# A gated delta-rule layer pipelined over eight batches: two program orders changed, on TensorE and on VectorE

### What does this kernel compute?

```python
# delta attention, per batch; h = layernorm(x), 4 heads of 32, chunks of 32 tokens
q, k, v = (short_conv(h @ W, conv) for each)          # 4 taps, times its sigmoid
beta, gamma = sigmoid(h @ Wb), sigmoid(h @ Wgamma)
q, k = l2norm(mix * rotary(q) + (1 - mix) * q), ...   # k the same
T = eye + A                                           # A from the triangular elimination of each chunk
u, w = T @ (v * beta), T @ (k * beta)
def step(S, (qi, ki, ui, wi, g)):                     # the scan over 16 chunks
    u_t = ui - wi @ S
    o_i = qi @ S + tril(qi @ ki.T) @ u_t
    return g * S + ki.T @ u_t, o_i
core = rmsnorm(o) @ Wo
frac = rmsnorm(2*h + sum_i(shift(h, 2**i) * c0[i] + h * c1[i]))   # the mixer, 4 dilations
x = x + layernorm(core + sigmoid(h @ gate_w + gate_b) * frac)
# SwiGLU
z = layernorm(x)
x = x + layernorm((silu(z @ Wg.T) * (z @ Wu.T)) @ Wd.T)           # its last + is the closing addition
```

### What was edited?

On TensorE the second scan product of a slot (even step) comes behind the turned tiles, the output's turn, the second norm's variance and the mixer's variance of that slot; before, it came ahead of them (of the second norm's variance too). On VectorE the mixer goes from slot 10, ahead of the even step, to slot 11, behind the first tile's gate; the second norm's variance read and roots stay in slot 61 (13 of the period) but go from ahead of the even step to behind it; the closing addition goes from slot `down_slot + 5` to `down_slot + 8` (from 9 to 12 of the period) for all batches but the last, and the store with it. No operation is added or taken away.

```diff
+    finish_slot = lambda b: down_slot(b) + (5 if b == B - 1 else 8)
...
                 for b in due(n, 4):
                     spread(b)
+                for t in range(NT):
+                    for b in due(n, TILE_SLOT[t]):
+                        turn_tile(b, t)
+                for b in due(n, 58):
+                    turn_y(b)
+                for b in due(n, 60):
+                    d_variance(b)
+                for b in due(n, 15):
+                    frac_variance(b)
                 for k in range(7):
                     for b in due(n, 42 + k):
                         scan(b, 2 * k + 2)
-                for b in due(n, 15):
-                    frac_variance(b)
                 for j in range(3):
                     for b in due(n, (5, 6, 8)[j]):
                         project(b, j)
-                for t in range(NT):
-                    for b in due(n, TILE_SLOT[t]):
-                        turn_tile(b, t)
...
-                for b in due(n, 58):
-                    turn_y(b)
                 for b in due(n, 59):
                     d_centre(b, 0)
-                for b in due(n, 60):
-                    d_variance(b)
...
-                for b in due_by(n, lambda b: down_slot(b) + 6):
+                for b in due_by(n, lambda b: finish_slot(b) + 1):
                     d_store(b)
...
                     for b in due_by(n, slot):
-                        d_see(b, i)
-                        roots(vd, rd, td, s.d_root)
+                        if i == 1:
+                            d_see(b, i)
+                            roots(vd, rd, td, s.d_root)
...
-                for b in due_by(n, lambda b: down_slot(b) + 5):
+                for b in due_by(n, finish_slot):
                     d_finish(b)
...
-                for b in due(n, 10):
-                    mixer(b)
                 for k in range(7):
                     for b in due(n, 42 + k):
                         step(b, 2 * k + 2)
...
                 for t in range(NT):
                     for b in due(n, TILE_SLOT[t] + 1):
                         gate(b, t)
+                for b in due(n, 11):
+                    mixer(b)
+                for b in due(n, 61):
+                    d_see(b, 0)
+                    roots(vd, rd, td, s.d_root)
```

### What does the profiler show before the change?

The page is one execution under the profiler, slowest core; times in us unless marked ns, Lnnn a source line. Parts: engine busy times, 40 slices in busy tenths (PEclk is TensorE's granted clock), DMA queues, the critical chain, the costliest instruction groups (busy, mean ns, idle before and its releaser), DMA issues. The chain is left out here.

```text
span 2072.2 us, 43715 instructions
## 1 busy us (share of the span) xinstructions
PE 1686.5 (81%) x17498; PEld 922.3 (45%) x17498; DVE 1400.6 (68%) x2818; ACT 964.6 (47%) x1664; POOL 765.1 (37%) x896
## 2 busy tenths in 40 slices
PE   4789999988678999999999999855568787887665
PEld 2222222222335555555555555533355555655442
DVE  3787787771388788878888887526656766675343
ACT  1377777786135566666666665512122222222111
POOL 2111111100155555555455555201765435444400
PEclk9999999998589999999999999975556675677666
DMA  6222222200012111111111111001010110011000
GB/s 196 63 62 63 63 63 62 63 2 1 11 24 47 29 29 34 29 29 29 34 30 44 37 24 24 11 1 44 21 32 17 33 27 17 22 33 28 17 7 10
DMA packets 89592, 73.25 MB, mean 35 GB/s; under 512 B 59696, under 2 KB 76208, under 8 KB 88368
## 3 DMA queue, kind: packets, MB, share of 16 engines
q1 hardware_dynamic: 87088, 66.27, 13.9%
q10 hardware_dynamic: 2304, 4.20, 0.6%
HBM read 28.11 MB, written 18.87 MB: 23 GB/s over the span
## 5 line engine op out<-in xcount | busy, mean ns | idle before, releaser
L662 DVE TENSOR_REDUCE a_negm<-ps 128x2 f32<-128x1024 f32 x256 | 310.2, 1224 | 97.7 <-PE ps L263 93.2
L489 ACT ACTIVATE a_prob<-ps 128x512 f32<-128x512 f32 x512 | 279.3, 600 | 110.1 <-PE ps L283 106.5
L1263 POOL TENSOR_TENSOR b_prob<-b_prob,b_rden 128x1024 f32<-128x1024 f32 x64 | 121.4, 1897 | 252.1 <-DVE b_rden L1346 252.1
L263 PE MATMUL ps<-a_kst,a_qst 48*128 48x512 bf16 x512 | 164.7, 421 | 28.2 <-DMA a_kst<-a_spill 16.2
L1256 POOL TENSOR_TENSOR b_rot<-b_rot,b_swap 128x1024 f32<-128x1024 f32 x64 | 150.7, 2355 | 92.0 <-DVE b_swap L1316 92.0
L283 PE MATMUL ps<-a_qst,a_kst 51*128 51x512 bf16 x512 | 167.9, 401 | 13.6 <-ACT a_prob L489 9.6
L307 PE MATMUL ps<-a_prob,a_va 128*32 128x512 f32 x1024 | 144.1, 636 | 1.7
L1309 DVE TENSOR_TENSOR b_rot<-ps,b_direct 128x512 f32<-128x512 f32 x128 | 87.9, 686 | 82.6 <-ACT b_sq L1122 81.9
L1250 POOL TENSOR_TENSOR b_rot<-b_rot,b_root 128x1024 f32<-128x1024 f32 x64 | 121.9, 1904 | 53.1 <-DVE b_root_t L1294 53.1
L2180 POOL TENSOR_TENSOR c_rank<-c_own_a,c_own_u 128x126 f32<-128x126 f32 (+22 forms) x248 | 99.7, 402 | 81.6 <-DMA c_own_a<-c_a_rows 63.9
L868 PE MATMUL ps<-b_wqkv,b_h_in 128*128 128x512 f32 x256 | 126.6, 619 | 1.6 <-ACT b_v L1133 1.6
(11 more groups left out here) (323 smaller groups left out, 3822.3 us busy)
## 6 DMA issues: line engine op xcount, KB each, us to landing
b_past<-b_v SPq DMA_DIRECT2D x16, 512.0 KB, 4.3
a_spill<-a_parts SPq DMA_DIRECT2D x48, 128.0 KB, 2.4
a_qst<-a_spill SPq DMA_DIRECT2D x32, 192.0 KB, 3.6
a_kst<-a_spill SPq DMA_DIRECT2D x32, 192.0 KB, 4.4
b_past<-b_v SPq DMA_DIRECT2D x16, 384.0 KB, 5.8
c_own_a<-c_a_rows SPq DMA_DIRECT2D x16, 256.0 KB, 4.0
a_spill<-a_parts SPq DMA_DIRECT2D x16, 192.0 KB, 2.9
a_spill<-a_parts SPq DMA_DIRECT2D x48, 64.0 KB, 2.1
```

What stands on the lines that cost most here:

```text
L263: return pe.matmul(ps[:, SC + 2 * (i % 2) + a, :], qst[stack, b % 2, p, tile(qt)], kst[stack, b % 2, p, :], start=True, stop=True)
L489: act.activation(prob[:, q % 3, 2 * (i % 2) + a, :], ps[:, EX + a, :], ACT.Exp).then_inc(s.exp_done.sem, 1)
L662: up(s.maxed, dve.tensor_reduce(negm[:, b % 2, u % NT, :, u // NT], ps[:, lo:lo + 2, :], AX.X, ALU.max, negate=True))
L1263: up(s.weighted, pool.tensor_tensor(part, part, rden[:, n % 2, :].unsqueeze(2).to_broadcast([P, H1, P]), ALU.mult))
```

### What were the times without the change?

| what | value |
|---|---|
| median of 3 runs | 2079.08 us |
| the profiled execution's own time | 2074.18 us |
| its span | 2072.2 us |
| TensorE matmul busy | 1686.5 us (81%) |
| VectorE busy | 1400.6 us (68%) |
| ScalarE busy | 964.6 us (47%) |
| GpSimd busy | 765.1 us (37%) |
| in 1673.60 to 1745.06 us, one period: TensorE / VectorE busy | 57.81 / 47.99 us |
| granted TensorE clock in that period | 0.67 |

### Faster or slower?

New time over old: 0.9966, so close to no change.

The kernel takes 2068.52 us after the change, against 2076.7 us before it in the same comparison: a ratio of 0.9966, 95% interval 0.995 to 0.9983. By the ratio that is 7 us (3.5 to 10) faster; the two medians differ by 8.2 us. The predicted time was 2066 us, the range 2049 to 2081 us.

What follows compares the result with a forecast made beforehand. TensorE was taken to set the pace, busy 57.8 of 71 us a period. Covered waits of 3.5 us less 1.5 us left 2 us in six periods, 12 us, plus 1 us for the clock: 2066 us, range 2049 to 2081 us.

Steps and rivals of the forecast that it cites:

- The gain in slots 10 to 15: TensorE's waits in the scan's slots: 3.5 us covered a period, 1.5 us taken back, 2 us left.
- covered waits: TensorE's waits for VectorE's additions: 0.80 us in slot 10, 1.42 in slot 11, 0.31 each in slots 12 to 15.
- 1.5 us that come back: Waits kept or new: boundaries of slots, the variance's wait for ScalarE, roots in slot 14, closing addition delaying slot 12's step.
- the 1.42 us wait: Slot 11: the wait goes, as mixer (3.22 us) and closing addition (0.69 us) no longer precede steps in slots 9 and 10.
- the roots kept a wait: Slot 14: the roots still hold a step, now of the even product, so 1.64 us stays.
- the variance's wait for ScalarE: Second norm's variance loses one scan pair's cover and waits about 0.6 us more than its 0.27 us.
- The first periods I count as even: The first periods, which have no scan, neither gain nor lose; the tail, without tiles, likewise.
- Six periods at 2 us: The six periods from 1532 to 1958 us each gain 2 us, 12 us in all.
- allowed for the clock: A busier TensorE may keep the higher clock longer: 1 us gained.
- the outcome held likeliest: Whole kernel faster by over 0.5%, chance 0.56; within 0.5% had 0.33, slower 0.11.
- The 0.69 us of the closing addition: VectorE's closing addition no longer stands ahead of a step; with the mixer's move this removes slot 11's 1.42 us wait.
- The way to the slower side: Mixer and closing addition hold slot 12's step and variance's chain 2 us more a period than freed: 2091 us; slower 0.11.

### Why was the prediction right, and where its sum was not?

**The main cause.** The kernel became 0.34% faster (interval 0.17 to 0.5%) because two of the four moves together take the mixer off the scan's path. With TensorE's new order and the mixer's move alone, roots and closing addition in their old places, the time is 0.9972 of before; with all four moves 0.9966. Either of the two by itself gives nothing that can be measured in the time: TensorE's order alone 0.9996, the mixer's move alone 1.0002, everything but the mixer's move 0.9997. Everything but TensorE's order gave 0.9982, with an interval (0.9963 to 1.0) that excludes neither no gain nor the whole of it. TensorE's waits, which repeat within some 0.3 us from scan to scan, separate them: between the scan's first product and SwiGLU's gate product behind it they sum to 5.8 us a period before, 5.5 us with TensorE's order alone, 5.3 us with the mixer's move alone, 5.1 us with everything but TensorE's order, 4.2 us with the two and 3.7 us after the change. Alone the two save 0.3 and 0.5 us, together 1.6 us.

The mixer holds VectorE for 3.7 to 3.9 us in the steady periods. In slot 10, ahead of the addition to the slot's second product, it makes the scan's third product wait 1.42 us (1.52 and 1.81 us in the two runs with TensorE's new order). Moved to slot 11, it makes the addition to the first product of slot 12, the scan's fifth, late instead. With TensorE's old order the sixth product then waits 1.39 us; with the new order the second norm's variance, 1.87 us that do not depend on the scan, stands ahead of the sixth product, and it waits 0 us. So the late addition needs the independent matmuls between the pair, and they need the mixer out of the slot before.

**The gain in slots 10 to 15: right.** The prediction summed 3.5 us of covered waits less 1.5 us that come back, 2 us a period. From the scan's first product to the next centring product it is 26.1 us before and 24.1 us after, in the mean of three periods. The parts were right too: the 1.42 us wait became 0.31 us, the roots kept a wait (1.64 us, then 1.68 us), and the variance's wait for ScalarE grew by 0.64 us, for which 0.6 us had been taken.

**"The first periods I count as even": wrong.** Three periods lose 1.3, 1.5 and 0.5 us. In the first two there is no scan, and VectorE before the change ran the mixer while TensorE turned tiles and ScalarE took their sigmoids. Behind the first tile's gate (VectorE's multiplication after a tile is turned), the mixer stands ahead of the second tile's gate, and the fourth tile's turn waits 2.91 us for it. With the mixer of the first two batches put back, those periods took 32.3 and 39.1 us, as before (32.2 and 39.2). What costs the third its 0.5 us no run isolates.

**Six periods at 2 us: mis-sized, and by luck the errors nearly cancelled.** The six had been counted to 1958 us, but before the change the last centring product starts at 1814.25 us. Only four full periods gained, 1.9 to 3.8 us each, 11.8 us in all. In slots 10 to 15 those four gained 8.15 us, 2 us each as forecast. The other 3.7 us lie in the slots between, where none of the covered waits stands; one microsecond had been allowed for the clock. Two of those stretches, 45.2 and 45.5 us before, were 43.95 us each after, with TensorE's clock at the higher level for the whole centring product instead of part or none of it; whether that comes from the change is open. What follows the last centring product, with the last two of the six, gained 1.5 us instead of 4 us. Less the 3.3 us of the first periods, the last two sub-layers became 10.0 us shorter in the profiles. The medians fell by 8.2 us, to 2068.52 us; 13 us had been forecast, from 2079.08 us to 2066 us. So the range held, but the gain is about half to two thirds of the one summed, and the outcome held likeliest, faster by over 0.5% (chance 0.56), did not come: 0.34% lies in the class within 0.5% (0.33).

**The closing addition and the roots: little.** The 0.69 us of the closing addition out of slot 9 was counted together with the mixer as what takes away the 1.42 us wait. By itself it does not: with the closing addition moved and the mixer back in slot 10, that wait is 1.81 us. What its move gives, with the two main moves in place, is 0.5 us of waits a period: the first tile's turn no longer waits 0.70 us for a convolution that stood behind the closing addition, and 0.25 us comes back ahead of the output's turn. The roots' move gives nothing: 2.01 us of wait in their old place, 0.31 and 1.68 us in the new. Put back together, the two cost 0.2 us a period (68.2 us instead of 68.0 us) and leave the time at 0.9972 instead of 0.9966, inside each other's interval.

**The way to the slower side.** A price of 2 us a period for the mixer in slot 12 was named. It exists, 1.39 us, but only with TensorE's old order.

### What carries over to other kernels?

When a long operation holds a short one in a serial chain between two engines, ask not only where it would be off the chain, but what the other engine has to do during it: here the same operation of 3.7 to 3.9 us made the chain wait 1.4 us in either slot until 1.87 us of independent matmuls stood ahead of the product that needs the late addition. An order chosen for the steady periods should be read in the filling periods too, where what it was meant to cover does not run; a condition on the batch index brought the first two periods back (32.3 and 39.1 us) and left slots 10 to 15 at 24.1 us, though the whole was not shown to be faster for it. And when unchanged code ahead of the change shifts by 11 us from profile to profile, measure from a mark inside the changed stage.

### What did the hardware show that was not expected?

A period came in two lengths, and the granted clock told which. Behind the centring products of batches 4 to 7 in all eight kernels (before, after and six that take up parts of the change), 32 in all, this shows: the product took 1.12 to 1.22 us in 21 of them, and from it to the scan's first product it was 43.6 to 44.7 us (46.6 us once, where another wait had grown from 0.8 to 2.1 us); it took 1.8 to 2.1 us in seven, and then it was 45.2 to 45.6 us; in the four between, 44.6 to 44.9 us. Three of the kernel before's four were of the long kind (45.2, 45.5 and 45.4 us), none of the four after the change (43.8 to 44.4 us). Each kernel has one profile, so whether the kind goes with the kernel or changes from one execution to the next is not shown.

The windows of the kernel before round one centring product (1742.46 us): busy times of TensorE, its weight loads, VectorE, ScalarE and GpSimd, then the granted clock, the DMA share and GB/s.

```profile
1738.50:1742.46 3.96, 3.96 (x13) 1.36 (x13) 0.63 (x2) 0.60 (x1) 3.07 (x3) 0.50 0.00 0
1742.46:1744.46 2.00, 2.00 (x9) 0.50 (x3) 1.48 (x3) 0.00 (x0) 2.00 (x2) 0.52 0.00 0
1744.46:1746.46 2.00, 2.00 (x13) 0.83 (x12) 1.42 (x2) 1.89 (x4) 1.79 (x3) 1.00 0.00 0
```

The same after the change (1743.26 us):

```profile
1739.34:1743.26 3.92, 3.92 (x19) 1.34 (x12) 0.72 (x3) 0.60 (x1) 2.98 (x3) 0.52 0.00 0
1743.26:1744.32 1.06, 1.06 (x11) 0.30 (x3) 0.82 (x3) 0.00 (x0) 1.06 (x1) 1.00 0.00 0
```

In both TensorE runs the gate and up products without a gap at the lower level, 1.2 GHz; before, the rise to 2.4 GHz comes at the end of the centring product, after, ahead of it, and the same product takes 2.07 us or 1.13 us. The scan's slots run at 0.50 in both, here before and after:

```profile
1716.50:1738.50 22.00, 16.25 (x146) 12.76 (x147) 11.46 (x36) 5.86 (x20) 14.97 (x31) 0.50 0.04 13
1719.10:1739.34 20.24, 16.44 (x146) 13.05 (x146) 11.63 (x35) 5.92 (x20) 15.09 (x31) 0.50 0.04 15
```

The Trainium skill, "TensorE: Matmul & The Clock Gate", Part 1, says that the array's clock has two states, half and full rate; this trace agrees, with 0.50 and 1.00 in these windows. Two of these long stretches lie in the four periods that gained, and they shrank by 1.2 us (45.18 to 43.95) and 1.5 us (45.49 to 43.95), which is most of the 3.7 us gained outside slots 10 to 15; why the rise falls ahead of the product after the change was not isolated by a run and stays open.
